# Front, logits, tail tile, 39 blocks and paired value bursts in a two-layer attention and expert kernel

## The diff under test

Five things change together. (1) The constant rows of the Q and K slots are written by nine DMAs at the start, from a constant tensor, instead of GpSimd's writes and three later DMAs; ScalarE issues two of the first four copies of maxima and runs one exponential early. (2) The router logits leave the opening; they become four steps of four tiles in group 0, in the ring of the maxima. (3) The end of the stream of maxima keeps the same delay before its last maximum row as elsewhere. (4) The layer-0 experts have 39 blocks, and the layer-1 hidden units are cut into five tiles of 124 or 125 and a tail of 64, whose two up products are one product of 128 columns. (5) The value products of two key tiles are issued one right behind the other, six bursts a group.

```diff
-NB0 = 2 * T // P + E
+NB0 = 2 * T // P + E - 1
-HS = [(115 * min(k, 4) + 114 * max(k - 4, 0), 115 if k < 4 else 114) for k in range(HT)]
+TW = 64
+HS = [(125 * k, 125 if k < 4 else 124) for k in range(HT - 1)] + [(H1 - TW, TW)]
+HD = [slice(0, hn) for _, hn in HS[:-1]] + [slice(0, P)]
+HP = [slice(0, hn) for _, hn in HS[:-1]] + [slice(P - TW, P)]
...
-    return steps + [d[1] for d in due]
+    for d in due:
+        steps += [("pad",)] * d[0] + [d[1]]
+    return steps
...
-    plans = {-1: maxima(14) + [("logits",)] + maxima(OPENING)}
+    plans = {-1: maxima(OPENING)}
...
+                if k == 0 and pair % 4 == 3 and pair < 16:
+                    plan.append(("logits", pair // 4))
...
 def value_steps(k, r):
-    if r < 2:
-        return [("pv", k - 1, NS - 2 + r)] + ([("evac", k - 1, 1)] if r == 1 else []) if k > 0 else []
+    if r % 2 == 0:
+        return []
+    if r == 1:
+        return [("pv", k - 1, NS - 2), ("pv", k - 1, NS - 1), ("evac", k - 1, 1)] if k > 0 else []
     if k == NG:
         return []
-    return [("pv", k, r - 2)] + ([("evac", k, 0)] if r - 2 == QT // 2 - 1 else [])
+    return [("pv", k, r - 3), ("pv", k, r - 2)] + ([("evac", k, 0)] if r - 2 == QT // 2 - 1 else [])
...
+            fill = region(0, 12288, I16).rearrange("p (s j o t) -> p s j o t", s=3, j=HG, o=2)
+            for s in range(3):
+                for rows_at, o, value in ((slice(KR, P), 0, 0), (slice(KR, TALL), 1, 0), (slice(TALL, P), 1, 2)):
+                    sp.dma_start(fill[rows_at, s, :, o, :],
+                                 bass.AP(spread_rows.tensor, (3 * HG * DK + value) * 2 * HG * KR,
+                                         [[0, rows_at.stop - rows_at.start], [0, HG], [1, S]])).then_inc(Z["rows_in"], 16)
...
-                pool.memset(QK[TALL:P, s, :, 1, :], 1.0).then_inc(Z["tall_set"], 1)
-                pool.wait_ge(Z["tall_set"], 2 * s + 1)
-                pool.memset(QK[TALL:P, s, :, 0, :], 0.0).then_inc(Z["tall_set"], 1)
...
+            act.activation(rs[:, 3, 0:2], rstd[:, 1, 0:2], ACT.Exp)
+            act.wait_ge(Z["rows_in"], 16 * 9)
+            act.wait_ge(Z["mrow_ready"], 1)
+            for j in (2, 3):
+                act.dma_start(QK[TALL:TALL + 3, 0, j, 0, 0:512], mrow[32 * j:32 * j + 3, 0, 0:512]).then_inc(mrow_in[0], 16)
...
+                if k == HT - 1:
+                    pe.matmul(psE[:, k % 2, 0:512], up_tail[s], XT1[:, e, :, :], start=True, stop=True).then_inc(Z["g1_ps"], 1)
+                    return
```

More of the change, by code:

```diff
@@ L25 @@
 I0 = 512
-NB0 = 2 * T // P + E
+NB0 = 2 * T // P + E - 1
 XB0, YB0 = 8, 4
-assert NB0 % XB0 == 0 and XB0 % YB0 == 0
+XLOOPS = NB0 // XB0
+assert NB0 % XB0 == XB0 - 1 and XB0 % YB0 == 0
 KR = 9 * DK
@@ L141, in maxima @@
         part = []
-        while place[0] < len(stream) and (place[1] < upto or stream[place[0]][0] != "p1"):
+        while place[0] < len(stream) and (place[1] < upto or stream[place[0]][0] not in ("p1", "pad")):
             step = stream[place[0]]
             place[0] += 1
-            place[1] += step[0] == "p1"
-            part.append(step)
+            place[1] += step[0] in ("p1", "pad")
+            if step[0] != "pad":
+                part.append(step)
         return part
-    plans = {-1: maxima(14) + [("logits",)] + maxima(OPENING)}
+    plans = {-1: maxima(OPENING)}
     half0 = exp_units(QT // 2)
@@ L282, in build @@
         b2_sb = region(13696, 128)
+        up_tail = [region(13824 + s * 2144 + H1 - TW, P) for s in range(2)]
         ew = [[region(13824 + s * 2144 + w * H1, H1) for w in range(2)] +
@@ L321, in build @@
             r_done p2_done mem_set zero_o x2_done wg_ps wg_done el_done sqrt_in sqrt_out
-            y1_done disp_ps disp_sb oh_ready dest_in sin_done u1_ps g1_ps hid1_done act1_done gate_zero lt_ps lt_sb"""
+            y1_done disp_ps disp_sb oh_ready dest_in sin_done u1_ps g1_ps hid1_done act1_done gate_zero lt_ps lt_sb tail_zero"""
         Z = {n: sem(n) for n in names.split()}
@@ L400, in _ @@
             store_parts(1)
[L401 to L404, removed]
             for g in range(NG):
-                sp.wait_ge(Z["tall_set"], 2 * min(g + 1, 3))
+                if g == 0:
+                    sp.wait_ge(Z["rows_in"], 16 * 9)
                 for half in range(2):
                     sp.wait_ge(Z["mrow_ready"], 2 * g + half + 1)
-                    for j in range(HG):
+                    for j in range(HG if g + half else 2):
                         sp.dma_start(QK[TALL:TALL + 3, g % 3, j, 0, 512 * half:512 * half + 512],
@@ L446, in _ @@
             sp.dma_start(vecs[:, 10:12], b1.rearrange("(c p) -> p c", p=P), allow_slow_non_contiguous=True).then_inc(Z["ld_L1"], 16)
-            with sp.Fori(0, NB0 // XB0 - 1) as i:
+            with sp.Fori(0, XLOOPS - 1) as i:
                 for c in range(XB0):
@@ L452, in _ @@
                     load_block(c, XB0 * i + c + XB0)
+            for c in range(XB0 - 1):
+                sp.wait_ge(Z["y_done"], XB0 * (XLOOPS - 1) + c + 1)
+                load_block(c, XB0 * XLOOPS + c)
             for c in range(YB0):
-                sp.wait_ge(yb_out[c], 16 * (NB0 // YB0))
+                sp.wait_ge(yb_out[c], 16 * ((NB0 - c + YB0 - 1) // YB0))
             for c in range(2):
@@ L464, in load_expert @@
                 if e >= 2:
-                    sp.wait_ge(Z["u1_ps"], HT * (e - 1))
-                for w, k in enumerate((w0k, w1k)):
-                    sp.dma_start(ew[s][w], k[e, :, :]).then_inc(w_in[s], 16)
+                    sp.wait_ge(Z["g1_ps"], HT * (e - 1))
+                sp.dma_start(ew[s][0], w0k[e, :, :]).then_inc(w_in[s], 16)
+                sp.dma_start(ew[s][1][:, TW:H1], w1k[e, :, 0:H1 - TW]).then_inc(w_in[s], 16)
+                sp.dma_start(ew[s][1][:, 0:TW], w1k[e, :, H1 - TW:H1]).then_inc(w_in[s], 16)
                 if e >= 2:
                     sp.wait_ge(Z["ew_free"], e - 1)
[L470 to L473, removed]
+                sp.dma_start(ew[s][2][0:125, 0:4, :],
+                             wok[e, 0:500, :].rearrange("(k p) m -> p k m", p=125)).then_inc(wo_in[s], 16)
+                sp.dma_start(ew[s][2][0:124, 4, :], wok[e, 500:H1 - TW, :]).then_inc(wo_in[s], 16)
+                sp.dma_start(ew[s][2][P - TW:P, 5, :], wok[e, H1 - TW:H1, :]).then_inc(wo_in[s], 16)
             for e in range(E):
@@ L537, in _ @@
                     scatter_results(c, YB0 * i + c)
+            for j in range(NB0 // YB0 * YB0, NB0):
+                scatter_results(j % YB0, j)
             pool.wait_ge(Z["pads1_in"], 32)
+            for s in range(2):
+                pool.memset(ew[s][2][0:P - TW, 5, :], 0.0)
+            pool.wait_ge(Z["disp_ps"], G1)
+            for s in range(2):
+                ins = pool.memset(hT1[0:P - TW, s, 5, :], 0.0)
+            ins.then_inc(Z["tail_zero"], 1)
             scatter_destinations()
@@ L649, in _ @@
                 x_copy(j + 1, j + 1)
-            with act.Fori(0, (NB0 - 4) // 2) as i:
+            with act.Fori(0, (NB0 - 3) // 2) as i:
                 for c in range(2):
@@ L654, in _ @@
                     x_copy(c + 1, 2 * i + c + 3)
[L655 to L658, removed]
+            silu(0, NB0 - 1)
             for c in range(4):
@@ L692, in gelu1 @@
                     act.wait_ge(Z["hid1_done"], HT * e + k - 1)
-                act.activation(act1[0:HS[k][1], k % 2, :], psE[0:HS[k][1], k % 2, 0:512],
+                act.activation(act1[HP[k], k % 2, :], psE[0:HS[k][1], k % 2, 0:512],
                                ACT.Gelu_apprx_tanh).then_inc(Z["act1_done"], 1)
@@ L782, in _ @@
             link(dve.memset(ones_f[:, :], 1.0))
+            dve.memset(O, 0.0).then_inc(Z["zero_o"], 1)
             def moments(b):
@@ L957, in _ @@
                     elif step[0] == "logits":
[L958 to L961, removed]
+                        c = step[1]
+                        ps = unit_ready()
+                        dve.tensor_copy(rt[:, 0, 4 * c:4 * c + 4, :], ps[:, 0:4 * E].rearrange("p (n e) -> p n e", e=E)).then_inc(Z["lg_sb"], 1)
+                        dve.wait_ge(Z["lg_sb"], c + 1)
+                        dve.sem_inc(Z["m_free"], 1)
+                        unit += 1
                     elif step[0] == "choice":
@@ L1045, in _ @@
                 result(j, j, 0)
-            with dve.Fori(0, NB0 // XB0 - 1) as i:
+            with dve.Fori(0, XLOOPS) as i:
                 for c in range(YB0, YB0 + XB0):
@@ L1050, in _ @@
                     result(c, XB0 * i + c, XB0 // YB0 * i + c // YB0)
-            for j in range(NB0 - XB0 + YB0, NB0):
+            for j in range(XB0 * XLOOPS + YB0, NB0):
                 if j + 2 < NB0:
@@ L1090, in _ @@
             ins.then_inc(Z["wprep"], 1)
-            dve.wait_ge(Z["lg_ps"], 2)
+            dve.wait_ge(Z["lg_ps"], 1)
             dve.tensor_copy(R[0].rearrange("p (c n) e -> p c n e", c=4),
                             psM[:, 0, :].rearrange("p (n c r) -> p c n r", n=4, c=4)[:, :, :, 0:E]).then_inc(Z["lg_sb"], 1)
```

(43 more changed lines are left out.)

3 lines of the change are left out of this document (2 added, 1 removed).

## The program it belongs to

```python
# layer 0
xn = layernorm(x)
Q, K, V = heads(xn @ WQ), heads(xn @ WK), heads(xn @ WV)      # 16 heads of 8
score = Q K^T / sqrt(8) + causal mask
score = exp(score - rowmax);  score /= rowsum
s = (score @ V) @ WO
selected, weights = top2(xn @ gate), softmax                  # 8 experts
g = silu(sum_e weight_e * ((silu(xn @ w1_e) * (xn @ w3_e)) @ w2_e))    # hidden 512
x = x + s * g
# layer 1
xn = layernorm(x)
s = xn + W2 gelu(W1 layernorm(context of cumulative sums))
g = silu(top-2 experts, capacity 64 of each group of 256:
         (gelu(xn @ w0_e) * (xn @ w1_e)) @ wo_e)              # hidden 688
x = x + s * g
```

## The kernel as it stood

| what | value |
|---|---|
| median of 3 runs | 700.66 us (699.96 to 702.42) |
| the profiled execution's own time, its span | 700.31 us, 698.5 us |
| TensorE busy | 614.1 us, 88% |
| VectorE, ScalarE, GpSimd busy | 485.8, 332.3, 177.3 us |
| 44 to 52 us: TensorE, VectorE, GpSimd busy; clock | 1.88, 7.86, 7.88 us; 0.50 |
| 56 to 60 us: VectorE busy | 0.00 us |
| 62 to 70 us: VectorE busy, of 8 us | 8.00 us |
| 110 to 240 us: TensorE, VectorE busy, of 130 us; clock | 128.66, 118.89 us; 1.00 |
| 500 to 560 us: TensorE, VectorE busy, of 60 us | 57.68, 50.74 us |
| layer-1 up products (L1603, fp32, two records each) | 96 records, mean 595 ns |

### Profiler output for the unedited kernel

How to read it: one execution, slowest core, us unless ns; L and a number is a source line. 1 busy time by engine, 2 the same in 40 slices (tenths; PEclk the granted TensorE clock), 3 DMA queues, 4 the chain that set the end, 5 groups by cost and what they waited for, 6 DMA issues and landing times.

```text
span 698.5 us, 12542 instructions
## 1 busy us (share of the span) xinstructions
PE 614.1 (88%) x4280; PEld 363.2 (52%) x4281; DVE 485.8 (70%) x1172; ACT 332.3 (48%) x590; POOL 177.3 (25%) x149
## 2 busy tenths in 40 slices
PE   2859899999999999898999999604899989999995
PEld 1516334344443434334999999602335555655653
DVE  6796989999998888701555555185998687832428
ACT  1722276676667566586555555322132542252232
POOL 2084000000013232220233333100028768722200
PEclk9965999999999999999999999955999999999999
DMA  3482144160612340013411111440002214310221
GB/s 102 170 273 54 51 173 144 49 190 2 191 30 69 94 140 22 21 43 117 108 50 49 46 45 31 121 137 0 0 2 61 62 50 123 128 36 15 78 59 60
DMA packets 51747, 55.82 MB, mean 80 GB/s; under 512 B 7313, under 2 KB 36145, under 8 KB 51633
## 3 DMA queue, kind: packets, MB, share of 16 engines
q1 hardware_dynamic: 47344, 48.30, 23.7%
q0 software_dynamic: 4352, 6.87, 3.1%
HBM read 40.75 MB, written 18.98 MB: 86 GB/s over the span
## 4 chain that ended last, share of the span: by engine, by line
PE 74%; DVE 16%; DMA 3%; issue 3%; ACT 2%; SPq 0%; ACTq 0%; DVEq 0%; POOLq 0%; PEldq 0%
PE banks L1500 10%; PE banks L1462 10%; PE banks L1408 10%; PE banks L1425 7%; PE banks L1616 6%; PE banks L1603 6%; PE banks L1606 6%; PE banks L1512 5%; PE banks L1661 3%; PE banks L1411 2%; DVE arena L951 2%; DVE mpart L954 1%; ACT arena L604 1%; PE banks L1625 1%; DMA arena<-results 1%
## 5 line engine op out<-in xcount | busy, mean ns | idle before, releaser
L604 ACT ACTIVATE arena<-banks 128x512 f32<-128x512 f32 (+1 forms) x304 | 160.1, 584 | 90.4 <-PE banks L1411 61.6
L1425 PE MATMUL banks<-arena 96*128 96x512 bf16 (+6 forms) x384 | 119.8, 343 | 3.1 <-DVE mpart L951 0.9
L1408 PE MATMUL banks<-arena 128*128 128x512 bf16 (+3 forms) x384 | 117.0, 333 | 3.9 <-ACT arena L604 1.4
L954 DVE TENSOR_REDUCE mpart<-banks 128x1 f32<-128x512 f32 x128 | 86.1, 685 | 7.2 <-PE banks L1425 7.2
L951 DVE CUSTOM_DVE_ANT_0 arena<-banks,arena 128x512 bf16<-128x512 f32 (+1 forms) x128 | 76.8, 619 | 11.6 <-PE banks L1425 8.5
L1462 PE MATMUL banks<-arena 128*9 128x512 f32 (+3 forms) x768 | 81.3, 498 | 0.1
L1408 PEld LDWEIGHTS banks<-arena 128*128 128x128 bf16 x384 | 37.3, 98 | 83.2 <-ACT arena L604 57.9
L1500 PE MATMUL banks<-arena 128*128 128x128 f32 x640 | 79.5, 278 | 0.7 <-ACT arena L624 0.7
L1500 PEld LDWEIGHTS banks<-arena 128*128 128x128 f32 x640 | 75.9, 195 | 1.3 <-ACT arena L624 1.3
L693 ACT ACTIVATE arena<-banks 115x512 f32<-115x512 f32 (+1 forms) x48 | 28.6, 597 | 78.3 <-PE banks L1603 73.8
L513 POOL DMA_INDIRECT dest<-idt,posn x32 | 42.1, 1317 | 83.4 <-issue 82.2
(11 more groups left out here) (258 smaller groups left out, 907.7 us busy)
## 6 DMA issues: line engine op xcount, KB each, us to landing
arena<-in_L_ffn_w_kernel_dram SPq DMA_DIRECT2D x16, 344.0 KB, 3.6
k_parts<-arena SPq DMA_DIRECT2D x6, 768.0 KB, 7.5
arena<-in_L_ffn_experts_w_dram SPq DMA_DIRECT2D x2, 2048.0 KB, 10.6
arena<-results SPq DMA_DIRECT2D x8, 512.0 KB, 6.1
arena<-k_parts SPq DMA_DIRECT2D x7, 576.0 KB
arena<-q_parts SPq DMA_DIRECT2D x28, 144.0 KB
slots<-in_pad_rows_dram SPq DMA_DIRECT2D x1, 2600.0 KB, 11.3
arena<-slots SPq DMA_DIRECT2D x40, 65.0 KB, 1.8
```

The costliest lines, as they stand in the source:

```text
L604: act.activation(Pr[:, r % 4, heads[0]:heads[-1] + 1, 0:n], ring_e[e % 3][:, 0:len(heads) * n].rearrange("p (j c) -> p j c", j=len(heads)) ...
L954: ins = dve.tensor_reduce(part, ps[:, 0:n], AX_X, ALU.max)
L1408: ins = pe.matmul(ring_e[e % 3][:, at * n:at * n + n], QK[:, slot, j, 1, P * kt:P * kt + P], QK[:, slot, j, 0, q:q + n], start=True, stop= ...
L1425: ins = pe.matmul(ps[:, at * n:at * n + n], QK[0:rows_p1, slot, j, 0, P * i:P * i + P], QK[0:rows_p1, slot, j, 1, 512 * half:512 * half + ...
```

## Measured

| kernel | median us | profiled execution, its span |
|---|---|---|
| before (runs beside it) | 701.54 (699.96 to 703.74) | 700.31, 698.5 |
| after | 682.72 (682.19 to 684.73) | 682.19, 680.4 |

A forecast was written before the change was run, and what follows sets the result against it. TensorE was taken to set the pace in attention, VectorE in group 0, with TensorE nearly full in the layer-1 experts. Sum: 700.7 - 11.5 (front) - 7.5 (bursts) - 1.5 (last row) - 2.8 (block) - 6.5 (tail) = about 671 us, range 662 to 681.

The forecast's parts named there:

- The GpSimd writes: Opening: TensorE waits 6.89 us for VectorE operations slowed while GpSimd writes; removing the writes saves about 6 us.
- The logits: Opening: router logits move into group 0 as four small steps, where VectorE is the limit; 5.5 us net saved.
- the opening's total: Opening: GpSimd writes and logits together, forecast as the front's -11.5 us.
- The bursts: Attention value products: a burst costs about 0.20 us at any width; some 47 joined, 9 us, of which -7.5 us kept.
- The later last maximum row: Stream of maxima: placing its last maximum row later was forecast to give -1.5 us.
- the two terms: Attention: the joined value bursts (-7.5 us) and the later last maximum row (-1.5 us).
- The block: Layer-0 experts: one block fewer, from (441.4 - 332.8) / 39, gives -2.8 us.
- The tail tile: Layer-1 experts: one up product of 0.86 us saved per expert, eight are -6.9 us, taken as -6.5.
- The strongest way to the other side: First group or two: TensorE stays at 1.2 GHz, some 45 us of products double, ending near 715 us; slower: 0.02.

## Looking back

### Why the prediction was right about the direction and too low on the time

The kernel went from 701.5 to 682.7 us, a ratio of 0.9735 (0.9699 to 0.9771), where 671 us (662 to 681) was forecast. Main cause of the gain: the opening no longer holds TensorE behind GpSimd's writes (with those writes and their three zero loads put back the kernel took 691.1 us, 8.4 more), and the value products run in half as many bursts (with single bursts it took 689.2 us, 6.4 more). Main cause of the shortfall: layer 1's expert 4 waits for its weights, which stand in SyncE's queue behind the load of the result destinations. With that load moved behind the weights, and nothing else, the kernel took 674.9 us, inside the forecast range. The kernel after was not timed beside these runs, and the kernel before moved by 0.8 us between them, so each such difference is uncertain by about 1 us.

**The GpSimd writes: mechanism right, size low.** The prediction took the wait of 6.89 us in the opening for one made by GpSimd and counted 6 us. After, the stretched VectorE operations take 0.20 us each and TensorE waits 1.07 us. With the writes back, a tensor-scalar operation and a cast of 128x16 elements took 2.92 and 3.31 us, each to the end of the running write, TensorE's wait was 6.89 us again, and the kernel lost 8.4 us. The rest came behind: a second wait of 2.66 us for the copies of the first negated maxima, likely held up by the zero loads in the DMA queues, and a clock of 0.68 over 52 to 80 us where after has 0.85. The Trainium skill, "SBUF — State Buffer", section "Who interferes with whom", says that a cast or tensor-scalar operation can need the ports that VectorE shares with GpSimd, and that the loser is blocked for the whole instruction. By that rule the two should last as long as the running write, and the trace agrees; a scalar-tensor-tensor operation of the same size between the two took 0.18 us.

**The logits: wrong in size.** 5.5 us were counted for taking them out of the opening; with them back there, and no GpSimd writes, the kernel took 684.8 us, 2.1 more. The step that failed is "VectorE ran out of work behind them ... I count 5.5 us net": the idle time was there, but the first exponentials' product comes only 4.2 us sooner without the logits (54.0 and 58.3 us), and of these 4.2 only 2.1 to 3.4 are left at the first turned (transposed) attention output. Their place inside group 0, four steps of about 1 us, takes back the rest; it was put too low. With the term above too small and this one too large, the opening's total came out near (11.1 us ahead at the first turned output, against 11.5), and that is luck twice over: three other kernels with the same opening were 9.8 us ahead.

**The bursts: the price of a joint right, what is kept of it too high.** About 0.20 us for each place where two bursts are joined was read from bursts of different widths, and 7.5 us forecast after losses to VectorE. A joint saves 0.21 us in the traces (a pair of 512 columns takes 1.93 us, two single ones 2.14), and the change to single bursts cost 6.4 us. But from the first to the last turned output, where 46 joints stand (9.7 us at 0.21), TensorE took 224.5 us with joined and 227.6 with single bursts: 3.1 us, a third. From 110 to 240 us it stood idle 4.5 us with joined bursts, 3.5 with single ones and 1.3 before, so part of what TensorE saves it waits away. The rest comes ahead of the first turned output (86.0 and 82.6 us), where two joints stand: 1.3 us of it is a lucky opening in the profiled execution of after (83.9 us in three other kernels with joined bursts), and for the other 2.1 no run shows the cause. So the median's 6.4 us, near the forecast, is in part luck. The Trainium skill, "TensorEngine Tiling (Array Packing)", section "Key Properties", states that changing the tiling mode drains TensorE. The trace is in line with that: the fixed cost is paid where four-strip products meet whole-array ones and does not depend on the width. The later last maximum row was not tried by itself. In all, attention gave 6.5 us from the first to the last turned output, against 9.0 for the two terms; the 3.4 us that are not the bursts' are left to the later row, for which 1.5 was forecast, and to whatever else changed there.

**The block: right.** 2.8 us forecast, 2.7 between the first block and the products behind the last.

**The tail tile: the step that made the forecast miss.** The 688 hidden units of an expert now lie in five tiles and a tail of 64 whose two up products are one. The prediction said "eight are -6.9 us; I take -6.5, since TensorE is nearly full there". With six equal tiles put back the kernel took 683.5 us: the tail was worth 0.8. Two things ate it.
- A busy share near 1 was taken as proof that a product removed is time removed. There are two accumulation buffers. The tail gives VectorE and ScalarE 0.86 us of TensorE's time to finish with a buffer, where a full tile gives 1.72, and VectorE has another operation of 2.28 us to do in between. TensorE's next product in that buffer came 1.23 to 1.48 us after its neighbour and not 0.86. An expert went from 15.66 to 15.41 us, later ones to 15.27. With the weight wait out of the way, the tail was worth 3.6 us in all (674.9 against 678.5 us).
- The kernel before already had a wait of 2.6 us for the weights of expert 4, the seventh in its list of TensorE's waits, and the prediction has no term for it. That wait ends at a time set by another chain: 32 scatters by GpSimd, then the load of the destinations, then the weights, in the order of one queue. Counted from the first up product, the weights came at 60.2 us before and at 63.4 after: the last scatter ended 3.1 us later (54.1 and 57.3), 2.0 of it because the tail brought a VectorE product of 2.28 us forward onto it, so that it took 2.94 us and not 0.96; and a third weight load was added. So 1.5 us of earlier need and 3.2 us of later arrival came on top of the 2.65 us of wait, 7.4 in all. TensorE came back from it at 0.50 of its clock, and four products took 6.0 us for 3.4. In this queue the weight loads were held by the wait that stands ahead of them; by the Trainium skill, "DMA: Bandwidth & Descriptors", section "Anatomy of one DMA — SWDGE (gpsimd) path", a semaphore wait is served by the issuing sequencer before dispatch. This trace, of SyncE's queue, shows the same: the three weight loads go out at 552.8 to 553.7 us, right behind the destination load at 552.4, with the buffer free since about 534.

From the first up to the last down product layer 1 so took 139.0 us and not 135.7, where 129 had been forecast. The tail's own 3.5 us, less 4.8 for the longer wait and 2.6 for the half clock behind it, comes to within 0.6 us of the 3.3 lost. Part of the loss is not the tail's: with six equal tiles, the wait left in, layer 1 took 138.3 us, with a wait of 3.6 us and half clock behind it. With the destination load moved, layer 1 took 129.3 us, part of it won from the wait that the kernel before had already; that move alone in the kernel before was not tried. The strongest way to the other side, half clock through the first groups, did not come: the clock was 0.67 from 52 to 60 us, 0.87 to 70 and 0.96 to 80.

### What to carry to other kernels

Before counting a saving on a busy engine, look in its list of waits for one that ends at a time set by another chain, however short: what is saved ahead of it is waited away. Then look at whether a queue makes that wait by its order alone; here moving one load behind three others was worth 7.8 us, twice the 3.6 us that the products removed give without the wait. In a ring of two buffers a saving is bounded by how fast the other engines free a buffer, not by the busy share; here 0.25 to 0.39 us were kept of 0.86. And when an experiment that takes a change back gives the size that was forecast, look where in the trace it arises: in the stage where nearly all the joined bursts are, only a third of their price was kept.

### What the runs showed of the hardware

- A VectorE operation of 128x16 elements that takes 0.20 us by itself took 2.92 and 3.31 us while GpSimd wrote 32x4096 bf16 elements in 3.51 us. That was foreseen; that the kernel lost 8.4 us with the writes and their zero loads back, more than the 6 us of the two operations, was not.
- TensorE's wait of 2.6 us in the kernel before left its clock at 1.00; the wait of 3.6 us at the same place with six equal tiles and that of 7.4 us after were both followed by 4 to 5 us of products at half speed (1.92 us for a pair of half products, against 1.02). Four products took 5.2 and 6.0 us for 3.4.
- GpSimd's scatters of destinations took 0.96 us, or up to 2.99 us each beside long VectorE operations on SBUF operands: the last one after began 0.17 us into a product of 128x2048 elements (2.28 us) and took 2.94 us. Their sum was 42.1 us before and 42.5 with six equal tiles, and 45.9 to 46.0 in all five kernels with the tail, though nothing in the scatters changed. It sets when the destinations can be loaded.
